# Two-layer graph network: a block's finished attention sums copied by ACT instead of DVE

**Trace summary.** One profiled execution on the slowest core, in us unless ns is written; L12 is line 12 of the kernel. 1 busy time (PEld: TensorE's weight loads), 2 busy tenths in 40 slices (PEclk: granted clock), 3 DMA queues, 4 the chain that ended last, 5 costly groups with the idle time before them and its releaser, 6 DMA issues. The chain is left out here.

```text
span 3471.4 us, 60201 instructions
## 1 busy us (share of the span) xinstructions
PE 2873.6 (83%) x12528; PEld 1727.6 (50%) x12529; DVE 2363.7 (68%) x4151; ACT 1584.5 (46%) x5772; POOL 1890.7 (54%) x1931
## 2 busy tenths in 40 slices
PE   4887767777777776899998999999999999999980
PEld 2442222222222222688885666666666666666620
DVE  4653333333333334555556999999999999999997
ACT  2540000000000000322226889888989898988950
POOL 1017777777777775111115555555555555555567
PEclk9997777777776776899999999999999999999995
DMA  2447777777777775344447888889988998899875
GB/s 88 148 169 203 208 207 207 208 208 208 208 208 208 208 207 153 124 150 144 145 147 285 315 317 314 318 316 318 312 318 315 316 318 314 316 316 317 317 246 199
DMA packets 263476, 828.04 MB, mean 239 GB/s; under 512 B 35237, under 2 KB 35239, under 8 KB 263402
## 3 DMA queue, kind: packets, MB, share of 16 engines
q0 software_dynamic: 197504, 693.22, 60.7%
q1 hardware_dynamic: 58910, 121.60, 10.0%
q10 hardware_dynamic: 7020, 12.80, 1.0%
HBM read 750.45 MB, written 77.83 MB: 239 GB/s over the span
## 5 line engine op out<-in xcount | busy, mean ns | idle before, releaser
L1079 POOL DMA_INDIRECT kv<-kv_d,src_t x880 | 845.8, 961 | 633.4 <-PE acc L1214 466.1
L1099 ACT ACTIVATE kv<-kv 128x64 f32<-128x64 f32 x4400 | 1145.9, 337 | 14.3
L797 POOL DMA_INDIRECT rows<-y_d,src_t x880 | 847.0, 962 | 484.9 <-issue 252.2
L1214 PE MATMUL acc<-kv,hot 128*128 128x260 f32 x3520 | 961.1, 396 | 77.5 <-issue 52.6
L917 PE MATMUL pss<-rows,hot 128*128 128x512 f16 x1760 | 558.3, 449 | 270.7 <-DMA rows<-y_d,src_t 246.4
L1214 PEld LDWEIGHTS acc<-kv,hot 128*128 128x128 f32 x3520 | 632.7, 190 | 292.0 <-issue 168.8
L1126 DVE TENSOR_TENSOR kv<-kv,ps_q 128x1024 f32<-128x1024 f32 x440 | 533.2, 1212 | 16.3 <-issue 9.3
L1137 DVE TENSOR_REDUCE score<-kv 128x16 f32<-128x1024 f32 x440 | 532.6, 1211 | 0.0
L1017 ACT ACTIVATE var<-var 128x512 f32<-128x512 f32 x2 | 1.3, 629 | 1126.2 <-DVE var L1004 1126.2
L1195 PE MATMUL ps_q<-sums,hotT 128*128 x1760 | 454.7, 381 | 1.7 <-ACT hotT L1087 1.7
L830 DVE TENSOR_SCALAR rd<-psc 128x1 f32 (+1 forms) x49 | 7.8, 158 | 539.9 <-PE psc L919 539.9
(11 more groups left out here) (183 smaller groups left out, 2908.8 us busy)
## 6 DMA issues: line engine op xcount, KB each, us to landing
kv_d<-w_raw SPq DMA_DIRECT2D x49, 512.0 KB, 2.8
rows<-y_d,src_t POOLq DMA_INDIRECT x880, 3.7
kv<-kv_d,src_t POOLq DMA_INDIRECT x880, 5.5
y_d<-y SPq DMA_DIRECT2D x49, 256.0 KB, 2.0
x_d<-w_raw SPq DMA_DIRECT2D x49, 256.0 KB, 3.2
h_d<-w_raw SPq DMA_DIRECT2D x49, 256.0 KB, 3.4
h1b<-h_d SPq DMA_DIRECT2D x49, 256.0 KB, 4.6
early_x<-x_d SPq DMA_DIRECT2D x49, 256.0 KB, 4.9
```

The costliest lines, as they stand in the source:

```text
L797: pool.indirect_dma_start(rows[:, u, g, :], None, y_d[0:N, :], bass.IndirectOffsetOnAxis(src_t[:, m:m + 1], 0)).then_inc(rows_in[u], 16)
L1079: pool.indirect_dma_start(kv[:, u, g, :], None, kv_d[0:N, :], bass.IndirectOffsetOnAxis(src_t[:, m:m + 1], 0)).then_inc(rows_in[u], 16)
L1099: last = nc.scalar.mul(v, v, weights(u)[:, b, h % HH:h % HH + 1])
L1214: last = nc.tensor.matmul(acc[:, ds(par * 2 + a * D, ACC)], hot[:, u, g, :], blocks(u)[:, 2 * g + a, HALF - HH:2 * HALF], start=False, sto ...
```

**Timings so far.**

| what | value |
|---|---|
| median of three runs (lowest, highest) | 3473.64 us (3473.17, 3477.32) |
| the profiled execution | 3474.33 us, span 3471.4 us |
| whole span, busy: PE, DVE, ACT, POOL | 83%, 68%, 46%, 54% |
| L1126 multiply on DVE, x440 | mean 1212 ns |
| L1137 reduce on DVE, x440 | mean 1211 ns |
| L1148 copy of finished sums on DVE, x49 | mean 690 ns |
| L1099 scaling of one head on ACT, x4400 | mean 337 ns |
| L1214 totals on PE, x3520 | mean 396 ns |
| L1205 opening of sums on PE, x98 | mean 333 ns |

**Computes.**

```python
Q = (x @ Wq).reshape(N, H, d); K = (x @ Wk).reshape(N, H, d); V = (x @ Wv).reshape(N, H, d)
score = jnp.einsum('ehd,ehd->eh', K[src], Q[dst]) * scale
score = jnp.exp(jnp.clip(score, -5.0, 5.0))[..., None]
msg = V[src] * score
wV = jax.ops.segment_sum(msg, dst, num_segments=N)
Z = jax.ops.segment_sum(score, dst, num_segments=N)
return (wV / (Z + 1e-06)).reshape(N, D)
```

**Change tried.** ACT gets the two copies of a block's finished sums, with the reading of the step's flag and the branch around them, between its first half of scaled rows and its cast. DVE loses them. PE's test whether to open sums, and the opening, now come after the wait for ACT's first half; the wait for the clipped scores there is dropped, and the second half of totals alone waits for ACT's second half.

```diff
@@ -1099,16 +1099,34 @@
                                 last = nc.scalar.mul(v, v, weights(u)[:, b, h % HH:h % HH + 1])
                             last.then_inc(by_act[g], 1)
 
+                        def flush(at, par):
+                            ended = acc[:, ds(par * 2, 2 * D)].rearrange("p (a c) -> p a c", a=2)
+                            nc.scalar.copy(sums[:, ds(at + D, HEADS)].rearrange("p (a h) -> p a h", a=2), ended[:, :, 0:HH])
+                            nc.scalar.copy(sums[:, ds(at, D)].rearrange("p (a c) -> p a c", a=2), ended[:, :, HH:ACC])
+
+                        def flush_ended(s, i, u):
+                            if not isinstance(s, int) or s:
+                                [new] = load_values(mybir.EngineType.Activation, new_t, s, 1, 1)
+                                with act.If(new):
+                                    [at] = load_values(mybir.EngineType.Activation, col_t, s - 1, 1, (WINDOWS - 1) * WIDTH)
+                                    [par] = load_values(mybir.EngineType.Activation, par_t, s - 1, 1, D)
+                                    act.wait_ge(ps_made, s + U)
+                                    alone(act)
+                                    flush(at, par)
+
                         def at(i, u):
                             if step := steps(i, u, -1):
                                 exponentials(*step)
                                 weigh(*step, 0)
+                                flush_ended(*step)
                             if step := steps(i, u, 2):
                                 copy_hot(*step)
                             if step := steps(i, u, -1):
                                 weigh(*step, 1)
 
                         times(act, at, -2, 1)
+                        act.wait_ge(ps_made, U + STEPS)
+                        flush((WINDOWS - 1) * WIDTH, (WINDOWS - 1) % 2 * D)
 
                     @block.vector
                     def _(dve):
@@ -1141,21 +1159,6 @@
                         def clip(s, i, u):
                             dve.wait_ge(reduced, s + 1)
                             nc.vector.tensor_scalar(score[:, u, :], score[:, u, :], -5.0, 5.0, ALU.max, ALU.min).then_inc(clipped, 1)
-
-                        def flush(at, par):
-                            ended = acc[:, ds(par * 2, 2 * D)].rearrange("p (a c) -> p a c", a=2)
-                            nc.vector.tensor_copy(sums[:, ds(at + D, HEADS)].rearrange("p (a h) -> p a h", a=2), ended[:, :, 0:HH])
-                            nc.vector.tensor_copy(sums[:, ds(at, D)].rearrange("p (a c) -> p a c", a=2), ended[:, :, HH:ACC])
-
-                        def flush_ended(s, i, u):
-                            if not isinstance(s, int) or s:
-                                [new] = load_values(mybir.EngineType.DVE, new_t, s, 1, 1)
-                                with dve.If(new):
-                                    [at] = load_values(mybir.EngineType.DVE, col_t, s - 1, 1, (WINDOWS - 1) * WIDTH)
-                                    [par] = load_values(mybir.EngineType.DVE, par_t, s - 1, 1, D)
-                                    dve.wait_ge(ps_made, s + U)
-                                    alone(dve)
-                                    flush(at, par)
 
                         def at(i, u):
                             if step := steps(i, u, 0):
@@ -1166,14 +1169,10 @@
                                 reduce(*step)
                             if step := steps(i, u, 3):
                                 one_hot(*step)
-                            if step := steps(i, u, -1):
-                                flush_ended(*step)
                             if step := steps(i, u, 0):
                                 clip(*step)
 
                         times(dve, at, -3, 1)
-                        dve.wait_ge(ps_made, U + STEPS)
-                        flush((WINDOWS - 1) * WIDTH, (WINDOWS - 1) % 2 * D)
 
                     @block.tensor
                     def _(pe):
@@ -1199,7 +1198,7 @@
                         def open_sums(s, i, u):
                             [par] = load_values(mybir.EngineType.PE, par_t, s, 1, D)
                             [new] = load_values(mybir.EngineType.PE, new_t, s, 1, 1)
-                            pe.wait_ge(clipped, s + 1)
+                            pe.wait_ge(by_act[0], s + 1)
                             with pe.If(new):
                                 for a in range(2):
                                     nc.tensor.matmul(acc[:, ds(par * 2 + a * D, ACC)], zero[0:1, 0:P], zero[0:1, 0:ACC],
@@ -1207,9 +1206,10 @@
                             return par
 
                         def total(s, i, u, g, par):
-                            pe.wait_ge(by_act[g], s + 1)
                             if g == 0:
                                 pe.wait_ge(by_dve, s + 1)
+                            else:
+                                pe.wait_ge(by_act[g], s + 1)
                             for a in range(2):
                                 last = nc.tensor.matmul(acc[:, ds(par * 2 + a * D, ACC)], hot[:, u, g, :],
                                                         blocks(u)[:, 2 * g + a, HALF - HH:2 * HALF],
```

**Effect.** New time over old: 1.0025, so close to no change.

The changed kernel takes 3482.17 us (median of 15 runs, 3478.79 to 3486.41), the kernel before beside it 3473.67 us (15 runs, 3471.9 to 3477.32): a ratio of 1.0025, 95% interval 1.0017 to 1.0033, so 8.5 us slower. The profiled execution took 3479.93 us, its span is 3478.1 us.

What follows compares the result with a forecast made beforehand. The prediction took a path through PE and ACT, 6.37 us for two steps, as the limit between copies. Its terms, -24 + 29 + 9 = 14 us slower, gave near 3486 us, with a range of 3455 to 3512 us.

Steps and rivals of the forecast that it cites:

- What bounds the loop: Attention loop between copies: a path through PE and ACT, not DVE alone, sets the pace, 6.37 us for two steps.
- What DVE's relief is worth: Finished-sum copies removed from DVE in the loop: 0.5 us saved for each of 48, 24 us off.
- What the copies cost on ACT: Same copies on ACT ahead of its cast: about 0.6 us each after 0.23 us free waiting, 29 us on.
- What opening late costs: PE opening sums behind its wait for ACT's first half: 0.1 us more in each of 48 opening steps, 5 us.
- What the test behind the wait costs: PE's branch on opening sums, behind its wait for ACT's first half: a guessed 0.01 us in every step, 4 us.
- The other side: Attention loop: ACT's 150 us idle absorbs the copies, DVE's relief counts fully, about 3452 us; chance of over 0.2% faster 0.27.

**Why the direction was right, and which terms were not.**

The main cause of the outcome is that PE tests for a new block behind its wait for ACT's first half of scaled rows, which are what PE's totals of a step add up. The test takes 207 ns on PE's sequencer in all steps that open nothing. Before the change it ran, in the steps that this wait holds up, while PE waited in any case; now it runs between ACT's end and PE's totals, which start 0.405 us after that end in place of about 0.23. With the copies left on ACT and only the test put ahead of the wait again, the kernel took 3467.55 us, ratio 0.9978 to the kernel before (0.9969 to 0.9987), where the whole change gives 1.0025 (1.0017 to 1.0033). The loop from first to last totals took 1448.6 us with the test ahead and 1467.3 us with it behind: the test's place costs 18.7 us of the loop (14.6 us in the medians of the times, 16 by the two ratios) and turns a gain into a loss. With DVE still copying, the same reordering costs less, 6.4 us of the loop and 6.6 us of the time.

- **What bounds the loop.** The prediction took a path as the limit between copies, 6.37 us for two steps: from PE's totals over its transpose, ACT's cast, scaled rows and exponentials to PE's totals two steps on, though DVE was busy for 98.2% of the loop. This held, but only just: the median pair of steps took 6.545 us before, and DVE alone would need 6.28. With a further read of a table behind the wait, the way from ACT to PE was 0.435 us longer and the loop 90.8 us longer, near 440 x 0.435 / 2 = 96 us: what is added to this path is paid once in two steps. The timeline of the changed kernel has 6.55 us for two steps, the same pieces but for the last, longer by 0.18 us.
- **What DVE's relief is worth.** Taken as 0.5 us for each of 48 copies, 24 us. With all copying left out and PE's order as it was, the loop fell from 1457.0 to 1434.1 us: 22.9 us. This term was right with PE's order as it was. The reason given, that the steps behind a copy make good part of it, also shows: against no copies, a copy on DVE lengthens the step behind the opening by 0.68 us (3.048 to 3.731), and the next step is 0.24 us shorter (3.425 to 3.186). With the test behind the wait, the same copies cost only 8.9 us.
- **What the copies cost on ACT.** Taken as 0.6 us each, 29 us. That was twice too much. The copies are about as long as forecast (585 and 165 ns), and in the traces the cast comes 0.78 us after ACT's first half at the opening step in place of 0.19 with no copies, medians of the kernels with the test ahead: a delay of 0.59 us. But without copies ACT waits 0.45 us for PE ahead of the cast in the step behind, and with them 0.01: 0.44 us of the delay is taken up by that wait. The loop with ACT copying and the test ahead is 1448.6 - 1434.1 = 14.5 us above the one without copies, 0.30 us a copy, where 0.59 - 0.44 leaves 0.15; what the other 0.15 is, no run shows. With the test behind it is 12.8 us. The prediction's error here is the rule that a delay on the path is passed on whole: the prediction counted only the 0.23 us of waiting ahead of one cast, not that of the next step.
- **What opening late costs.** Taken as 0.1 us in each of 48 steps, 5 us. With the opening alone put behind ACT's first half, the kernel took 3476.64 us beside 3476.02 us of the kernel before, ratio 1.0004 (0.9994 to 1.0013), and the loop 1456.7 us: nothing.
- **What the test behind the wait costs.** Taken as a guess of 0.01 us in every step, 4 us. It is 18.7 us once ACT copies, and 6.7 us while DVE copies. The prediction had the mechanism, and named the 0.23 us between ACT and the totals, but did not read the test's own duration, which the profile of the kernel before already had: 207 ns at the median of 440 tests. From it, 440 x 0.18 / 2 = 40 us would have been an estimate of the upper bound, and about half of it came: the median pair of steps took 6.545 us before in any case, so that a path of 6.55 us can add little to them. With DVE copying and only PE's part of the change, the kernel is 1.0017 times the kernel before (1.0008 to 1.0026).
- **The sum.** Forecast -24 + 29 + 5 + 4 = +14 us, which on 3473.64 us is 3488 and not quite the 3486 that stands there. Measured by loops, the change gave +10.3 us, and 8.5 us in the medians of the times. Its two parts aren't independent. Counted with the copies moved first, moving them gives -8.1, opening late -0.3 and the test behind the wait +18.7. Counted with PE's order changed first, that order gives +6.4 and moving the copies then +3.9. Either way the forecast of 3486 us was close to 3482.17 us because two errors cancelled, which is luck: in the first count the copies on ACT are 14.5 us too dear and the test 15 us too cheap, in the second DVE's relief is taken as 24 us and gave 8.9, and ACT's copies are taken as 29 us and cost 12.8.
- **The other side.** A faster kernel, near 3452 us, was to come if ACT's idle time takes up the copies. It does for about half of their forecast cost, and the kernel with the test ahead is faster by 0.22%; the change as made hides that behind the test.

Behind a slower path, relief of DVE is worth less: with the test behind the wait, the loop takes 1463.4 us with DVE copying and 1467.3 us with ACT copying, no gain from the move (in the times, ratios of 1.0017 and 1.0025 with overlapping intervals). DVE's copies cost only 1463.4 - 1454.5 = 8.9 us there, in place of 22.9. Much of what DVE gains there goes into waiting: without the copies it waits 34.3 us for ACT's exponentials, with them 8.8; with the test ahead it is 15.9 and 6.0.

The Trainium skill, in its page "Perfetto Trace Analysis", has this order in its section "Sequencer Loop": engine instructions are pushed into a queue and wait there, a control instruction is executed by the sequencer itself. This case's trace agrees in so far as the test starts 0.04 us behind the end of ACT's half in the changed kernel, and ahead of it in the step shown of the kernel before.

What stays open: what the rest of the 0.405 us beside the test's 0.207 is made of, why the steps behind an opening got faster (3.731 to 3.432 us) when PE's order alone was changed, and why the loop without copies still takes 3.239 us a step where the path gives 3.19. No run parts that.

**What to carry to other kernels.**

In this kernel a register test on PE cost nothing while PE waited in any case, and lengthened the way from ACT to PE by 0.18 us once it stood behind the wait; a table read there added 0.435 us more. So keep tests and reads ahead of the wait for the engine that comes last, and put the wait inside the branch if only the branch needs it. When work moves to another engine, measure the reordering that the move requires by itself; here the move by itself gained 8 us, the reordering by itself lost 6, and together they lost 10, so the two parts have to be measured together as well. And a delay on a path that two engines share was passed on here only in part, 0.30 us of 0.59, since a wait in the next step took up much of it.

**What was not expected of the hardware.**

The same kind of test takes very different times on the engines' sequencers. Medians from the profiles: PE 207 ns, ACT 45 ns (both in the changed kernel), DVE 56 ns (before). On PE it matters whether it jumps: 207 ns where it jumps over the opening, 75 ns where it goes on into it. On ACT (45 and 40 ns) and DVE (56 and 50 ns) it hardly matters. Here ACT's and DVE's:

```profile
L1110 ACTq COMPARE_BRANCH  x439: 40/45/53, 1855.8 to 3320.5; - x147
```

```profile
L1153 DVEq COMPARE_BRANCH  x439: 50/56/63, 1858.4 to 3312.6; - x147
```

The Trainium skill, in its page "Advanced Engine Details and Errata", section "Control Flow Timing", states about 108 ns for a compare-and-branch, without telling engines apart. No engine's test for a new block in this loop shows that; the measurement decides, 207 ns or 75 ns on PE and about 50 ns on ACT and DVE. A read of one table value into a register of PE's takes 283 to 287 ns here (medians by table), longer than the test itself.
